# Causal, local and multi-query attention as one interleaved program

## The chip, the cores and the metric

The kernel runs on one core of a Trainium2 chip. TensorE (PE) multiplies matrices into PSUM, which has eight banks of 512 float32 a partition here; VectorE (DVE), ScalarE (ACT) and GpSimd (POOL) do the element work, and SyncE (SP) issues the transfers. Each engine works off its own list of instructions in order and waits for others by semaphores. The metric is device microseconds of one execution.

## What is computed

Four sequences of 512 tokens of width 128 pass two blocks. Cut to what matters:

```python
xn = layernorm(x)
x = x + causal_attention(xn, Wq, Wk, Wv) + two_layers(xn)      # block 0
xn = layernorm(x)
x = x + multi_query_attention(xn) + gated_ffn(xn)              # block 1

def two_layers(x):          # twice, over 2 x 1024 of the same width; 8 heads of 64
    qkv = shift(x) @ wqkv; q, k = rotary(l2norm(q) * qs), rotary(l2norm(k) * ks)
    x = x + local_attention(q, k, v) @ wo      # windows of 64, each with the one before
    h = layernorm(shift(x)) * g + b
    return x + (a * gelu(g2)) @ w2 + b2        # a, g2 = split(h @ w1 + b1)
```

Here the 4 x 512 tokens go through the two layers as they come, sequence by sequence. Multi-query attention has 8 query heads on one key and value head of 128, and the gated part uses integer weights divided by 127. Products that need float32 accuracy are split: a high and a low part of each operand (type fp32r), three matmuls for one (`split_matmul`).

## The kernel before

It is three programs, one behind the other, with a barrier between. `attention_block` (causal) normalises the four sequences, transposes them, and makes causal attention of one job per sequence, tiles of 128 queries. `windowed_block` runs the two layers: a step is one layer of one sequence, 8 steps; a unit is four heads of a step, 16 units; each unit has four tiles (two windows of two head pairs). `attention_block` again, not causal, does multi-query attention, 32 jobs (8 heads of 4 sequences) of four tiles each, with the gated feed-forward part between.

In each program, the order is made from a table of times per kind of item (`L0_AT`, `WIN_AT`, `L1_AT`), repeated per tile or unit; each engine walks the sorted items (`windowed_block` shifts kinds per engine). Items of a tile: S (scores on TensorE, maximum on VectorE), E (exponential with row sums, ScalarE), I (reciprocal on VectorE, weights times it on GpSimd), TR (transposes on TensorE, then copies of the transposed weights), AV (product with the values), O or WO (output), and for local units QK (projection, squares on ScalarE, rotation and sums on VectorE), NORM, NA (the norms applied on GpSimd), QT (transposes of queries and keys), VP (values). A step ends with LT (transposes of the shifted rows), LS and LN (statistics, normalisation), LB, G and A (the feed-forward products) and W2.

PSUM: each program has banks of its own. The local one has two for scores (`scores`), two for transposed weights (`wT_ps`) and a ring of four for the rest; the multi-query one two, two, a ring of two and one each for the value product and the summed output (`o_ps`, `y_ps`). In a ring, TensorE's next job takes the next bank and waits until ScalarE and VectorE have read what the job before in that bank left (`Ring.before`). Weights of the second block are loaded and split at the start of the third program (two parts of them earlier).

Of the kernel before, what the change touches and what calls it, by code (L numbers as in the profile page):

```python
# [29 lines left out]
RSQRT_MAGIC = float(0x5F3759DF)  # L51


def f32(ap):

    return ap.bitcast(F32)


class Ring:

    def __init__(self, banks, order, act_order, dve_order):
        self.banks = banks
        self.order = order
        self.at = {job: j for j, job in enumerate(order)}
        self.act = {job: j + 1 for j, job in enumerate(act_order)}  # L70
        self.dve = {job: j + 1 for j, job in enumerate(dve_order)}

    def bank(self, job):
        return self.at[job] % self.banks

    def filled(self, job):
        return self.at[job] + 1

    def before(self, job):

        j = self.at[job] - self.banks
        return self.order[j] if j >= 0 else None
# [3 lines left out]

# [5 lines left out]

def chained(eng, sem, count):
# [9 lines left out]

# [9 lines left out]
def project_qk(nc, ps, keep, l, b, i, u):  # L113

    wh, wl = layer_w(keep["w_h"], l)[0], layer_w(keep["w_l"], l)[0]
    c = (u % 2) * 2 * P
    tok = slice(i * P, (i + 1) * P)
    return split_matmul(nc, ps, (keep["hh"][:, b, tok], keep["hl"][:, b, tok]),
                        (wh[:, 0:2, c:c + 2 * P], wl[:, 0:2, c:c + 2 * P]))


def rotate_on_dve(nc, ps, keep, l, i):

    heads = ps.rearrange("p (m h d) -> p m h d", m=2, h=4)
    cos = keep["tables"][:, l, 0, :, i, :].unsqueeze(2).to_broadcast([P, 2, 4, DH])
    nc.vector.tensor_tensor(keep["rot_a"][:, i % 2, :].rearrange("p (m h d) -> p m h d", m=2, h=4),  # L126
                            heads, cos, ALU.mult)
    H2 = DH // 2
    for half in range(2):
        o, f = half * H2, (1 - half) * H2  # L130
        sin = keep["tables"][:, l, 1, :, i, o:o + H2].unsqueeze(2).to_broadcast([P, 2, 4, H2])
        out = keep["rot_b"][:, i % 2, :].rearrange("p (m h d) -> p m h d", m=2, h=4)
        last = nc.vector.tensor_tensor(out[:, :, :, o:o + H2], heads[:, :, :, f:f + H2], sin, ALU.mult)
    return last


def sum_squares(nc, keep, u, i):

    return nc.vector.tensor_reduce(keep["sumsq"][:, u % 2, 8 * i:8 * i + 8],
                                   keep["sq"][:, i % 2, :].rearrange("p (h d) -> p h d", d=DH), AX_X, ALU.add)  # L140


def norm_part(nc, link, keep, u, part):

    v, y, t = keep["sumsq"][:, u % 2, :], keep["norm_inv"][:, u % 2, :], keep["newton"][:]
    if part == 0:
        link(nc.vector.scalar_tensor_tensor(v, v, NORM_FLOOR, v, ALU.max, ALU.max))  # L150
        link(nc.vector.tensor_scalar(y.bitcast(I32), v.bitcast(I32), 1, None, ALU.logical_shift_right))
        link(nc.vector.tensor_scalar(y.bitcast(I32), y.bitcast(I32), -1.0, RSQRT_MAGIC, ALU.mult, ALU.add))
    link(nc.vector.scalar_tensor_tensor(t, y, -0.5, y, ALU.mult, ALU.mult))
    link(nc.vector.scalar_tensor_tensor(t, t, 1.0, v, ALU.mult, ALU.mult))
    return nc.vector.scalar_tensor_tensor(y, t, 1.5, y, ALU.add, ALU.mult)  # L155


def add_rotation(nc, keep, i):

# [12 lines left out]

# [1413 lines left out]
```

## Time and profile before

| | |
|---|---|
| median of 3 runs | 841.22 us (839.85 to 843.07) |
| the profiled execution | 843.54 us, its span 841.8 us |
| TensorE (PE) | 726.9 us busy, 86% |
| VectorE (DVE) | 675.1 us, 80% |
| ScalarE (ACT) | 521.9 us, 62% |
| GpSimd (POOL) | 455.7 us, 54% |
| mean granted clock of TensorE | 0.951 of full speed |

Matmuls are pipelined, so that TensorE's busy time holds the tail of each; the distance of two starts tells what one costs in a row. Full speed of its clock is 2.4 GHz, the other level 1.2.

### The profile page before, as it was taken

The page shows a single profiled execution, that of the slowest core. Times are in us where ns is not written, and L with a number is a line of the kernel's source. Part 1 is how long each engine was busy: PE and PEld are TensorE (multiplying, and loading weights), DVE is VectorE, ACT ScalarE, POOL GpSimd, SP SyncE. Part 2 cuts the span into 40 slices and gives each one's busy share as a digit, 9 for nine tenths or more (in the row PEclk, how much of TensorE's full clock was granted, in tenths as well). Part 3 has the DMA queues.
Part 4 walks back from the last instruction along what each step waited for, and adds up shares of the span by engine and source line. Part 5 has one row for each costly group of instructions (what it writes and reads, how often), then busy time and mean ns, then how long its engine had stood idle before and what let it go on. Part 6 is the DMA issues. An engine that isn't in the chain of part 4 may idle for free. (4 is left out here: it accounts for less than half of the span.)

```text
span 841.8 us, 15484 instructions
## 1 busy us (share of the span) xinstructions
PE 726.9 (86%) x4832; PEld 593.1 (70%) x4832; DVE 675.1 (80%) x1591; ACT 521.9 (62%) x1407; POOL 455.7 (54%) x420
## 2 busy tenths in 40 slices
PE   2678689797997979879798746999999999999997
PEld 1466577676776767767677524888887888788886
DVE  6886798999888988888995544987788778877875
ACT  2554677676776768666576323677666756775663
POOL 5576576586665676756663433454435434443441
PEclk9889999999899999989899977999999999999999
DMA  5010000000000010010000001000000000000000
GB/s 160 26 52 27 19 20 21 20 19 21 2 20 19 20 34 2 20 34 20 20 14 8 19 0 57 0 1 1 1 14 1 1 1 14 1 2 1 14 1 14
DMA packets 13984, 15.60 MB, mean 19 GB/s; under 512 B 1616, under 2 KB 12368, under 8 KB 13904
## 3 DMA queue, kind: packets, MB, share of 16 engines
q1 hardware_dynamic: 13904, 14.61, 6.1%
q8 instruction: 41, 0.67, 0.3%
q14 instruction: 39, 0.32, 0.1%
HBM read 7.26 MB, written 1.05 MB: 10 GB/s over the span
## 5 line engine op out<-in xcount | busy, mean ns | idle before, releaser
L433 POOL TENSOR_TENSOR l_weights<-l_weights,l_inv 128x512 f32<-128x512 f32 (+3 forms) x144 | 145.8, 1014 | 172.8 <-DVE l_inv L692 172.8
L699 DVE TENSOR_TENSOR l_WL<-l_wT_ps,l_WH 128x512 fp32r<-128x512 f32 (+3 forms) x144 | 95.3, 662 | 52.3 <-ACT l_WH L510 51.9
L510 ACT CAST l_WH<-l_wT_ps 128x512 fp32r<-128x512 f32 (+3 forms) x144 | 82.1, 570 | 74.4 <-PE l_wT_ps L829 74.1
L160 POOL TENSOR_TENSOR rot<-rot_a,rot_b 128x512 f32<-128x512 f32 x64 | 81.5, 1284 | 56.7 <-PE win_bank L1391 48.4
L520 ACT ACTIVATE l_weights<-l_scores,l_negmax 128x512 f32<-128x512 f32 (+3 forms) x144 | 97.8, 679 | 18.9 <-DVE l_negmax L685 18.6
L685 DVE TENSOR_REDUCE l_negmax<-l_scores 128x1 f32<-128x512 f32 (+3 forms) x144 | 95.2, 662 | 3.5 <-PE l_scores L90 1.4
L1200 ACT ACTIVATE win_weights<-win_scores,win_negmax 128x128 f32<-128x128 f32 x256 | 90.9, 375 | 7.0 <-DVE win_negmax L1342 6.6
L1111 POOL TENSOR_TENSOR win_weights<-win_weights,win_inv 128x512 f32<-128x512 f32 x64 | 66.7, 1042 | 44.9 <-DVE win_inv L1356 44.9
L829 PE MATMUL l_wT_ps<-ident,l_weights 128*128 128x128 f32 x552 | 84.6, 274 | 0.6 <-POOL l_weights L433 0.6
L829 PEld LDWEIGHTS l_wT_ps<-ident,l_weights 128*128 128x128 f32 x552 | 69.1, 142 | 18.6 <-POOL l_weights L433 1.8
L168 POOL TENSOR_TENSOR rot<-rot,norm_inv 128x512 f32<-128x512 f32 x64 | 65.7, 1057 | 15.4 <-DVE norm_inv L155 15.4
L1485 PE MATMUL win_scores<-win_KT,win_QBD 128*128 128x128 f32 x512 | 68.5, 277 | 0.0
L1485 PEld LDWEIGHTS win_scores<-win_KT,win_QBD 128*128 128x128 f32 x512 | 63.2, 194 | 0.8
L88 PE MATMUL l_o_ps<-l_WH,l_VH 128*128 128x512 f32 (+2 forms) x144 | 59.9, 416 | 0.8 <-ACT l_oT L485 0.8
L88 PE MATMUL l_scores<-l_KH,l_QH 128*128 128x512 f32 x128 | 56.0, 438 | 5.0 <-ACT l_weights L520 5.0
L90 PE MATMUL l_o_ps<-l_WH,l_VL 128*128 128x512 f32 (+2 forms) x144 | 56.3, 391 | 0.0
L89 PE MATMUL l_o_ps<-l_WL,l_VH 128*128 128x512 f32 (+2 forms) x144 | 56.1, 390 | 0.0
L1200 ACT ACTIVATION_READ_ACCUMULATOR win_weights<-win_scores,win_negmax 128x1 f32 x256 | 54.5, 213 | 0.0
L126 DVE TENSOR_TENSOR rot_a<-win_bank,tables 128x512 f32<-128x512 f32 x60 | 41.1, 685 | 16.5 <-PE win_bank L90 11.4
L1350 DVE COPY win_wT<-win_wT_ps 128x512 f32<-128x512 f32 x64 | 43.5, 679 | 13.4 <-PE win_wT_ps L1466 13.3
L88 PE MATMUL win_bank<-w_h,hh 128*128 128x256 f32 (+1 forms) x124 | 51.4, 414 | 1.1 <-PEq L345 1.1
L1157 ACT CAST win_OTH<-win_bank 128x256 fp32r<-128x256 f32 x64 | 24.1, 376 | 44.9 <-PE win_bank L1407 44.0
(200 smaller groups left out, 2039.4 us busy)
## 6 DMA issues: line engine op xcount, KB each, us to landing
win_V<-win_V SPq DMA_DIRECT2D x32, 192.0 KB, 3.0
l_raw<-l_w_all_in SPq DMA_DIRECT2D x6, 519.0 KB, 3.7
x_tok<-l_x_in SPq DMA_DIRECT2D x4, 256.0 KB, 3.5
out_dram<-l_out_tok SPq DMA_DIRECT2D x4, 256.0 KB, 2.3
tables<-l_w_all_in SPq DMA_DIRECT2D x2, 288.0 KB, 3.3
l_int_w<-l_w_int_in SPq DMA_DIRECT2D x1, 576.0 KB, 4.9
l_tab<-l_rotary_in SPq DMA_DIRECT2D x1, 512.0 KB, 4.7
l_raw<-l_w_all_in SPq DMA_DIRECT2D x1, 512.0 KB, 4.0
```

Source lines behind the costliest of these rows:

```text
L88: nc.tensor.matmul(out, lh, rh, start=start, stop=False)
L160: return nc.gpsimd.tensor_tensor(keep["rot"][:, i, :], keep["rot_a"][:, i % 2, :], keep["rot_b"][:, i % 2, :], ALU.add)
L168: return nc.gpsimd.tensor_tensor(r, r, k, ALU.mult)
L433: nc.gpsimd.tensor_tensor(w, w, inv[:, T % 8:T % 8 + 1].to_broadcast([P, n]), ALU.mult)\
L510: nc.scalar.copy(WH[:, j % 2, 0:n, i * P:(i + 1) * P], wT_ps[:, T % 2, 0:n * P].rearrange("p (k q) -> p k q", q=P))\
L520: nc.scalar.activation(weights[:, T % NP, 0:n], scores[:, T % 2, 0:n], ACT.Exp, bias=negmax[:, T % 8:T % 8 + 1], accum_out=rowsum[:, T % 8 ...
L685: nc.vector.tensor_reduce(negmax[:, T % 8:T % 8 + 1], scores[:, T % 2, 0:n], AX_X, ALU.max, negate=True).then_inc(max_ready, 1)
L699: nc.vector.tensor_tensor(WL[:, j % 2, 0:n, i * P:(i + 1) * P], wT_ps[:, T % 2, 0:n * P].rearrange("p (k q) -> p k q", q=P), f32(WH[:, j % ...
L829: last = nc.tensor.transpose(wT_ps[:, T % 2, k * P:(k + 1) * P], weights[:, T % NP, k * P:(k + 1) * P], ident[:])
L1111: nc.gpsimd.tensor_tensor(w, w, k, ALU.mult).then_inc(weights_ready, 1)
L1200: last = nc.scalar.activation(weights[:, T % NP, c * P:(c + 1) * P], scores[:, T % 2, c * P:(c + 1) * P], ACT.Exp, bias=negmax[:, T % 8, c ...
L1485: last = nc.tensor.matmul(scores[:, T % 2, c:c + P], QBD[:, u % 2, p, 2 * t + w, :, :].rearrange("p h q -> p (h q)"), KT[:, u % 2, p, k0:k ...
```

## The change

The three programs become one. Each engine has one list for the whole kernel, written out letter by letter (`ORDER`; capital letters are items of causal and multi-query attention, small ones of the local steps; `Plan` turns them into items). Local steps of one sequence stand between causal tiles, later between multi-query tiles: the first queries of multi-query attention are the 404th of TensorE's 968 items, the last product of the last local step the 692nd. All buffers are shared: three slots for weights instead of three or four per program, one buffer for token rows, one set of stages for weights.

Seven of the eight PSUM banks form one ring for all items, scores and transposes too, and the string `BANKS` gives the banks in strict rotation 0 to 6; the eighth sums the output of multi-query attention (`y_ps`). An item of TensorE so waits for the readers of the item seven before it in that ring.

Some work changes form. Transposed local weights are copied by ScalarE, not VectorE. Queries and keys are transposed by tile of 128 tokens, all four pieces into one bank, and copied in three smaller pieces. Statistics and normalisation of a step read PSUM directly. The value product and the output projection of multi-query attention go in halves of 256 queries. The gated part's low halves are made on GpSimd. The output projection of a local step goes by unit, two additions where there was one. The shifted rows are no longer copied to a buffer of their own: ScalarE writes the high part straight from `xresT` and VectorE the low part, in two halves of 64 partitions each, and LT is eight products of 64 columns with the identity. Weights come in twelve parts, cast by ScalarE, split by VectorE (three) and GpSimd; the second block's weights come in five parts through `tables` while local steps run.

```diff
+RB = 7
+NP = 3
+NQB = 4
...
+ORDER = {
+    "PE": (
+        "NVQKqqpqpqSSSNRpSQKRpRSRNttqOqSVZSRtSqQRsKtqRSRsNrsvrsOvVZtrtqSqvtrqSRvstRqswQKRpSprtsvqtrqtsqvrtqvS"
...
+BANKS = (
+    "0123456012345601234560123456012345601234560123456012345601234560123456012345601234560123456012345601"
...
+class Plan:
+    def __init__(self):
+        self.orders = {}
+        for engine, text in ORDER.items():
+            todo = {code: iter(self.items_of(engine, code)) for code in CODES}
+            self.orders[engine] = [next(todo[code]) for code in text if code in CODES]
...
-        return self.at[job] % self.banks
-        j = self.at[job] - self.banks
-        return self.order[j] if j >= 0 else None
+        self.banks = [int(c) for c in BANKS if c in "0123456"]
+        self.old = {}
+        last = {}
+        for x, k in zip(self.order, self.banks):
+            self.old[x] = last.get(k)
+            last[k] = x
+        return self.banks[self.at[job]]
...
-        scores = psum("scores", [P, 2, 4 * P])
-        wT_ps = psum("wT_ps", [P, 2, 4 * P])
-        bank = psum("bank", [P, RB, 512])
+        bank = ctx.enter_context(nc.psum_tensor("bank", [P, RB, 512], F32))
+        y_ps = ctx.enter_context(nc.psum_tensor("y_ps", [P, 512], F32))
...
-                        nc.vector.tensor_copy(wT[:, T % 2, :], wT_ps[:, T % 2, :]).then_inc(wT_copied, 1)
+                        nc.scalar.copy(wT[:, T % 2, :], ps).then_inc(act_used, 1)
...
-                        src = ps.rearrange("p (w q) -> p w q", w=NW)
-                        nc.scalar.copy(QBD[0:64, u % 2, p, :, 0, :], src[0:64])
-                        nc.scalar.copy(QBD[64:128, u % 2, p, :, 1, :], src[64:128]).then_inc(act_used, 1)
+                        src = ps[:, 0:2 * P].rearrange("p (c w q) -> p c w q", c=2, w=2)
+                        nc.scalar.copy(QBD[0:64, n % NQB, :, :, 0, :], src[0:64])
+                        nc.scalar.copy(QBD[64:128, n % NQB, :, :, 1, :], src[64:128])
+                        nc.scalar.copy(KT[:, u % 2, :, i * P:(i + 1) * P],
+                                       ps[:, 2 * P:4 * P].rearrange("p (c t) -> p c t", c=2)).then_inc(act_used, 1)
...
-                            last = nc.vector.scalar_tensor_tensor(h_tok[:, i, :], h_tok[:, i, :], mv[:, i, 0:1],
-                                                                  rstd[:, i:i + 1].to_broadcast([P, P]),
-                                                                  ALU.subtract, ALU.mult)
+                            last = nc.vector.tensor_scalar(h_tok[:, i, :], ps[:, i * P:(i + 1) * P], mv[:, i, 0:1],
+                                                           rstd[:, i:i + 1], ALU.subtract, ALU.mult)
...
-                        link(nc.vector.scalar_tensor_tensor(hid[:], silu_g[:, (b * FC + c) % 2, :], 0.5,
-                                                            bank[:, ring.bank(item), :], ALU.mult, ALU.mult))
-                        link(nc.vector.tensor_copy(HH[:, c, :], hid[:]))
-                        nc.vector.tensor_tensor(HL[:, c, :], hid[:], f32(HH[:, c, :]), ALU.subtract)\
-                            .then_inc(dve_used, 1)
+                        nc.vector.scalar_tensor_tensor(HH[0:m, k, :], ps[0:m], scale, gl[0:m, k, :], op, ALU.mult)\
+                            .then_inc(HH_ready, 1)
+                        dve.wait_ge(HH_ready, n_act_done[item])
+                        nc.vector.scalar_tensor_tensor(gl[0:m, k, :], ps[0:m], scale, gl[0:m, k, :], op, ALU.mult)\
+                            .then_inc(dve_used, 1)
...
+                        nc.gpsimd.tensor_tensor(HL[0:m, k, :], gl[0:m, k, :], f32(HH[0:m, k, :]), ALU.subtract)\
+                            .then_inc(hid_ready, 1)
...
-                        q0 = min(P * k, N - 2 * P) if causal else 0
-                        last = split_matmul(nc, o_ps[:, q0:N], (VH[:, b % 2, k, :], VL[:, b % 2, k, :]),
-                                            (WH[:, j % 2, k, q0:N], WL[:, j % 2, k, q0:N]),
-                                            start=k == 0, stop=k == NI - 1)
-                        if k == NI - 1:
-                            last.then_inc(o_ready, 1)
+                            for k in range(NI):
+                                last = split_matmul(nc, ps[:, 0:H], (VH[:, k, :], VL[:, k, :]),
+                                                    (WH[:, hf % 2, k, :], WL[:, hf % 2, k, :]),
+                                                    start=k == 0, stop=k == NI - 1)
...
-                        ins = split_matmul(nc, y_ps[:], (wo_c(w_h, h), wo_c(w_l, h)),
-                                           (OH[:, j % 2, :], OL[:, j % 2, :]), start=h == 0, stop=h == NQ - 1)
-                        ins.then_inc(out_proj_done, 1)
+                        split_matmul(nc, y_ps[:, (hf % 2) * H:(hf % 2 + 1) * H], (w_h[:, o], w_l[:, o]),
+                                     (OH[:, hf % 2, :], OL[:, hf % 2, :]), start=first, stop=y_last[b] == item)\
+                            .then_inc(y_done, 1)
...
-                            last = nc.tensor.transpose(ps[:, i * P:(i + 1) * P], h32[:, i * P:(i + 1) * P], ident[:])
+                            nc.tensor.matmul(ps[:, o:o + 64], xresT[:, b, 1 + o:1 + o + P], ident[:, 0:64],
+                                             start=True, stop=True)
+                            last = nc.tensor.matmul(ps[:, o + 64:o + P], xresT[:, b, o:o + P], ident[:, 64:P],
+                                                    start=True, stop=True)
...
+                        for k in range(2):
+                            c = 2 * (u % 2) + k
+                            last = split_matmul(nc, ps, (LWH[l][1][:, c, :], LWL[l][1][:, c, :]),
+                                                (OTH[:, k, :], OTL[:, k, :]), start=k == 0, stop=k == 1)
...
+                def load_last(n):
+                    if n == 0:
+                        sp.wait_ge(dve_used, ring.dve[("wQK", U // 2 - 1, NI - 1)])
+                    else:
+                        sp.wait_ge(lw_low, n)
+                    dst, _, src, ints = lw_parts[n]
+                    k = src.shape[1]
+                    nc.sync.dma_start(stage[:, 0:k].bitcast(I32) if ints else stage[:, 0:k], src).then_inc(lw_loaded, 16)
```

The start of TensorE's list. Before, behind the keys' projection (`l_xh` and `l_xl` by `l_wqk`), the normalised tokens of the next sequence are transposed and the first causal scores follow:

```order
L88 MATMUL l_bank<-l_xh,l_wqk_h 128x512
L89 MATMUL l_bank<-l_xl,l_wqk_h 128x512
L90 MATMUL l_bank<-l_xh,l_wqk_l 128x512
L725 MATMUL l_bank<-ident,l_xn_tok 128x128 x4
L845 MATMUL l_scores<-l_KH,l_QH 128x256
L846 MATMUL l_scores<-l_KH,l_QL 128x256
L847 MATMUL l_scores<-masks,ident_bf 128x128
```

Now, at the same place, the first local projection of queries and keys (`hh` and `hl` by `w_h` and `w_l`) stands behind it:

```order
L217 MATMUL bank<-xh,wqk_h 128x512
L218 MATMUL bank<-xl,wqk_h 128x512
L219 MATMUL bank<-xh,wqk_l 128x512
L217 MATMUL bank<-w_h,hh 128x512
L218 MATMUL bank<-w_l,hh 128x512
L219 MATMUL bank<-w_h,hl 128x512
```

The local projections moved from behind all causal work to a place ahead of the first causal scores.

TensorE where local steps end and multi-query attention begins, before: the last W2 (`win_HH` by `w_h`), the block change (two branches), then the keys' projection (`hh` holds the normalised tokens by then):

```order
L89 MATMUL win_bank<-win_HL,w_h 128x512
L90 MATMUL win_bank<-win_HH,w_l 128x512
L1040 UNCONDITIONAL_BRANCH
L704 UNCONDITIONAL_BRANCH
L88 MATMUL l_bank<-hh,w_h 128x512
L89 MATMUL l_bank<-hl,w_h 128x512
L90 MATMUL l_bank<-hh,w_l 128x512
```

Now, in the middle of the list, a piece in which both run (`weights` and `WH` multi-query transposes and value product in halves, `wT` by `V` the local value product, `hh` by `w_h` a local projection, `KH` by `QH` multi-query scores, `h_tok` a step's normalised rows):

```order
L1114 MATMUL bank<-ident,weights 128x128 x4
L1246 MATMUL bank<-wT,V 64x64 x8
L217 MATMUL bank<-w_h,hh 128x512
L218 MATMUL bank<-w_l,hh 128x512
L219 MATMUL bank<-w_h,hl 128x512
L217 MATMUL bank<-KH,QH 128x512
L218 MATMUL bank<-KL,QH 128x512
L219 MATMUL bank<-KH,QL 128x512
L1275 MATMUL bank<-ident,h_tok 128x128 x4
L217 MATMUL bank<-WH,VH 128x256
L218 MATMUL bank<-WL,VH 128x256
```

What stood on two sides of a block change stands item by item between each other, each in the next bank of the one ring.

## Rows read from the trace of the kernel before

**Rows 1.** Busy microseconds (instructions) per stretch, clock, DMA share, GB/s, by windows.
```profile
core 0: us, PE busy (x) PEld busy (x) DVE busy (x) ACT busy (x) POOL busy (x), PEclk, DMA share, GB/s
0.00:79.00 79.00, 48.67 (x232) 38.79 (x232) 60.34 (x161) 36.50 (x85) 50.82 (x54) 0.89 0.23 70
79.00:472.00 393.00, 336.40 (x2840) 277.41 (x2841) 340.04 (x840) 268.27 (x832) 254.82 (x226) 0.95 0.07 19
472.00:509.00 37.00, 20.76 (x98) 14.41 (x96) 14.52 (x35) 6.80 (x12) 9.08 (x8) 0.78 0.00 1
509.00:550.00 41.00, 35.69 (x167) 28.32 (x168) 31.43 (x62) 23.90 (x53) 18.90 (x16) 0.90 0.09 30
550.00:830.00 280.00, 278.17 (x1468) 228.77 (x1466) 224.88 (x490) 185.24 (x425) 122.12 (x118) 1.00 0.01 4
```

**Rows 2.** Waits, 79 to 472 us: who waits for whom, us, times, longest.
```profile
PE win_bank L1441 <- DVE win_h_tok L1266: 18.8, 6, 3.1
DVE win_wT L1350 <- PE win_wT_ps L1466: 13.3, 15, 1.2
```

**Rows 3.** Chain of waits at the seam: start us, us, what.
```profile
510.02 4.95 DMA l_int_w<-l_w_int_in
```

**Rows 4.** Timeline of TensorE, steady multi-query part: start us, us, line, tiles.
```profile
646.56 0.60 PE L829 MATMUL l_wT_ps<-ident,l_weights 128*128 128x128 f32 x4
646.91 0.48 PE L88 MATMUL l_scores<-l_KH,l_QH 128*128 128x512 f32 x1
647.23 0.40 PE L89 MATMUL l_scores<-l_KL,l_QH 128*128 128x512 f32 x1
647.47 0.40 PE L90 MATMUL l_scores<-l_KH,l_QL 128*128 128x512 f32 x1
```

**Rows 5.** Timeline of TensorE, inside a local step.
```profile
252.02 0.39 PE L1479 MATMUL win_scores<-masks,ident_bf 128*128 128x256 bf16 x2 [1.16 <-ACT win_weights L1200]
...
253.06 0.36 PE L88 MATMUL win_bank<-w_h,hh 128*128 128x256 f32 x1
253.26 0.28 PE L89 MATMUL win_bank<-w_l,hh 128*128 128x256 f32 x1
253.38 0.28 PE L90 MATMUL win_bank<-w_h,hl 128*128 128x256 f32 x1
...
255.32 0.69 PE L1407 MATMUL win_bank<-win_wT,win_V 128*64 128x64 f32 x16
255.94 0.38 PE L88 MATMUL win_bank<-w_h,hh 128*128 128x256 f32 x1
```

**Rows 6.** Timeline of TensorE's weight loads, the same place.
```profile
253.38 0.19 PEld L88 LDWEIGHTS win_bank<-w_h,hh 128*128 128x128 f32 x1
```

**Rows 7.** Groups by line and shape: count, busy us, mean ns, idle before.
```profile
L1350 DVE COPY win_wT<-win_wT_ps 128x512 f32<-128x512 f32 x64 | 43.5, 679 | 13.4 <-PE win_wT_ps L1466 13.3
...
L1242 DVE TENSOR_TENSOR win_OTL<-win_bank,win_OTH 128x256 fp32r<-128x256 f32 x64 | 26.7, 417 | 4.6 <-ACT win_OTH L1157 4.6
...
L1266 DVE SCALAR_TENSOR_TENSOR win_h_tok<-win_h_tok,win_mv,win_rstd 128x128 f32<-128x128 f32 x32 | 23.7, 798 | 0.1
...
L638 DVE TENSOR_TENSOR l_OL<-l_o_ps,l_OH 128x512 fp32r<-128x512 f32 x32 | 21.8, 682 | 2.2 <-ACT l_OH L489 2.2
...
L1141 ACT COPY win_KT<-win_bank 128x512 f32<-128x512 f32 x32 | 17.2, 589 | 0.4
...
L578 DVE TENSOR_SCALAR l_xn_tok<-x_tok,l_mv,l_rstd 128x128 f32<-128x128 f32 x28 | 9.9, 418 | 1.2 <-POOL l_rstd L407 1.2
...
L666 DVE TENSOR_TENSOR l_HL<-l_hid,l_HH 128x512 fp32r<-128x512 f32 x12 | 8.3, 693 | 0.4
...
L1249 DVE TENSOR_TENSOR xresT<-win_bank,xresT 128x512 f32<-128x512 f32 x8 | 5.5, 686 | 7.6 <-PE win_bank L90 7.6
```

**Rows 8.** Timeline of the start and of the end, all engines.
```profile
3.46 0.87 DVE L535 BATCH_NORM_STATS2 l_stats<-x_tok 128x6 f32<-128x128 f32 x4 [3.46 <-DMA x_tok<-l_x_in]
...
838.28 0.69 DVE L674 TENSOR_TENSOR l_out_tok<-l_bank,x_tok 128x512 f32<-128x512 f32 x1 [2.80 <-PE l_bank L819]
```

More of the change, by code:

```diff
@@ new lines, with items_of, count @@
+class Plan:
[4 more added lines that the diff above has]
+            self.orders[engine] = [next(todo[code]) for code in text if code in CODES]
+    @staticmethod
+    def items_of(engine, code):
+        kind, items = CODES[code]
+        items = [(kind,) + x for x in items]
+        if engine == "SP" and kind == "wVP":
+            return [x for x in items if x[2] == 1]
+        if kind == "aO" and engine == "DVE":
+            return items[B:]
+        if kind == "aW" and engine in ("DVE", "POOL"):
+            return [x for x in items if (x[1] in W_ON_DVE) == (engine == "DVE")]
+        return items
+    def count(self, engine, kinds):
+        return {item: n + 1 for n, item in enumerate(x for x in self.orders[engine] if x[0] in kinds)}
@@ L73, in bank, with filled @@
     def bank(self, job):
-        return self.at[job] % self.banks
-    def filled(self, job):
-        return self.at[job] + 1
+        return self.banks[self.at[job]]
+    def filled(self, *jobs):
+        return max(self.at[job] for job in jobs) + 1
     def before(self, job):
-        j = self.at[job] - self.banks
-        return self.order[j] if j >= 0 else None
+        return self.old[job]
 def split_matmul(nc, out, lhs, rhs, start=True, stop=True):
@@ L110, in layer_w @@
     return qkv, wo, w1, w2
[L113 to L134, printed above, removed]
@@ L137, in sum_squares @@
[L137 to L155, printed above, removed]
@@ L327, in attention_block @@
[L327 to L343 removed]
+        x_stats = sem("x_stats")
@@ L414, in _ @@
                         n = item[1]
[L416 removed]
+                        pool.wait_ge(w_high, n + 1)
                         low, high, whole = w_parts[n]
[L418 to L425 removed]
@@ L1206, in _ @@
+                        k = chunk_slot[item]
+                        old = chunk_before[item]
+                        if old is not None:
+                            act.wait_ge(hid_ready, n_hid[up_of(old)])
+                        else:
+                            wait_low(act, W_PARTS - 1)
+                        nc.scalar.activation(gl[0:m, k, :], ps[0:m], ACT.Gelu, bias=cols[0:m, s // B, 6 + c:7 + c])\
+                            .then_inc(act_used, 1)
             @block.vector
-            def _(dve):
+            def _(dve_engine):
+                dve = Waits(dve_engine)
@@ L1208, in _ @@
                 link = chained(dve, dve_link, [0])
-                h32_uses = 0
-                for item in order("DVE"):
+                for item in DVES:
                     kind = item[0]
@@ L1255, in _ @@
                         for i in range(NI):
[L1256 to L1270 removed]
+                            dve.wait_ge(h_stats, 2 * NI * s + NI)
```

2062 lines of the change are left out of this document (964 added, 1098 removed), and 24 rows, old and new, of tables (L0_AT, L1_AT, WIN_AT, WIN_SHIFT).

## The prediction

> **What bounds the kernel now.** First the stretches, which group busy time by stage [rows 1]. The reader is to see five pieces: 0 to 79 us causal attention and the first projections, 79 to 472 the local-attention steps, 472 to 509 their thin end, 509 to 550 the start of multi-query attention, 550 to 830 its steady part. In the steady part TensorE is busy 278.2 of 280.0 us at a granted clock of 1.00: it is the bound, VectorE has 224.9. In the long stretch of local attention VectorE is busy 340.0 of 393.0 us (86.5%) and TensorE 336.4 at a clock of 0.95; neither is full. In the two pieces from 472 to 550, 78 us, TensorE is busy 56.5 us, much of it at the lower clock (0.78 and 0.90).
>
> Then the waits of the long stretch [rows 2]: TensorE stands 18.8 us in six waits for the normalised rows of a step, 3.1 us each, VectorE 13.3 us for transposed weights to copy. So the chain inside one step ends last there, and nothing else was queued to fill it. The chain of waits at the seam [rows 3] shows 4.95 us for the integer weights, with all engines behind them.
>
> Last the timeline of TensorE, since its busy time is not its work. In the steady part starts lie 0.23 us apart for 512 columns (647.23 to 647.47), and four transposes cost 0.44: 0.35 to the next start, and 0.09 more than 0.23 for the matmul behind them [rows 4]. With 256 columns the distance is 0.12; one local score tile takes 1.04 (252.02 to 253.06), one local value product 0.62 [rows 5].
>
> From these the work at full clock. Multi-query: one head has 30 matmuls of 512 columns and 4 groups of transposes, 6.97 + 1.76 = 8.73 us; one batch adds 30 such matmuls and 4 groups, 8.73 again; 36 x 8.73 = 314 us. Local attention, per four heads of one step: projections 12 x 0.23 + 12 x 0.12 = 4.2, eight groups of transposes 3.5, four score tiles 4.2, with 0.09 each behind them 4.5, four value products 2.5, output projection 6 x 0.23 = 1.4, half of a step's 27 feed-forward matmuls and two groups of transposes 3.6: 19.8, by 16 is 317; I take 320 for other switches. Causal: 24 matmuls of 512 columns (5.6), 12 groups (5.3), 40 transposes (4.4), 16 score tiles near 0.45 (7), 72 products of 256 columns (8.6): 31. Together 665 us of TensorE against a span of 841.8, so some 177 us are waits, low clock, start and end. VectorE has 675.15 busy [rows 1].
>
> **The change part by part.** *Work moved between engines.* 64 copies of transposed weights leave VectorE for ScalarE: 64 x 0.679 = 43.5 less there [rows 7], and 64 x 0.589 = 38 more on ScalarE, by the copy of the same size in that group. 32 normalisations become a tensor_scalar, (0.798 - 0.418) x 32 = 12 less. The gated unit's 12 low parts (8.3) go to GpSimd, the same number of cheaper copies goes, a second fused product comes: about 5 less. Eight more residual additions cost 8 x 0.686 = 5.5, the output's low part in halves 26.7 - 21.8 = 4.9, the halved low parts of the shifted input near 6 more. VectorE: 675 - 43.5 - 12 - 5 + 5.5 + 4.9 + 6 = 631. ScalarE goes from 521.9 to 560, and to 600 at most if each of 128 half-size copies paid half of 0.589 extra; GpSimd stays near 460. Neither gets near the span.
>
> *Halves.* Value product and output projection of multi-query attention run as two times 256 columns. By rows 5 two of them last 0.24 against 0.23: 480 matmuls more, 5 us at most, taken as 3. Here a rule of the Trainium skill speaks against the change: "TensorE: Matmul & The Clock Gate", section "The mechanism", says a weight load overlaps running matmuls only when they use different row groups. Row and rule differ: the 0.19 us load of 128x128 at 253.38 [rows 6] lies wholly inside matmuls that follow each other by 0.12.
>
> *Tails of the shifted transposes* (64 columns, not in the trace) lie between four transposes, 0.44, and eight products at 0.12, 0.96: taken as 4 us over eight steps. TensorE then has 665 + 3 + 4 = 672.
>
> *Two block changes go*, with their weights' load: the second set of weights is loaded, cast and split while local steps run.
>
> *One order.* What is late next follows from where each engine's list stands when the first multi-query queries are split. VectorE has by then issued all causal items, 52 of 64 local score tiles, 56 of 64 rotations, 12 of 16 output projections and 15 of 24 feed-forward chunks: 0.82 of the local work. Its local work is 340.0 + 14.5 = 354.5 [rows 1], less 43.5 and 12, plus 5.5 and 6: 310; with 60.3 for the causal stage and 5 for the new weights this front is 0.82 x 310 + 60 + 5 = 319 us. TensorE's front is 31 + 0.82 x 324 = 297. So VectorE bounds the front, and TensorE the rest, with 672 - 297 = 375 (VectorE 631 - 319 = 312, 83% of it; in the steady part it has 80%).
>
> How full is the bound engine? In the front VectorE is between the 86.5% of the long stretch (369 us) and 100% (319). The ratio of TensorE's to VectorE's work hardly changes, but the causal tiles fill holes that six waits of 3.1 us leave. I take 90%: 354. In the rest TensorE lies between 278.2/280.0 = 99.4% (377) and the pace of the local stage, 320 us of work in the 430 us from 79 to 509, 74% (504). I take 98%, near the steady row, because five of six jobs there are the same tiles: 383.
>
> *Seven banks in strict rotation* replace two for scores, two for transposes and two to four for the rest. The wait added is that TensorE's job waits for the readers of the job seven before it; behind it stands everything on TensorE, and VectorE and ScalarE starve after that. In the front a job comes each 354/404 = 0.88 us, so a bank is free for six. The longest holder is the step's normalisation, read twice, with a GpSimd power between: the wait of rows 2 shows it 3.1 us late. Between none and 8 x 3.1 = 25 us; below nothing is possible too, as a score no longer waits for one of two banks. It lies inside the two shares above.
>
> *Start and end.* VectorE's first work is at 3.46 us, and the first normalisation chain leaves holes: 6 us. The end: the last addition starts at 838.28 and the span ends at 841.8 [rows 8]; with the copy and transposes ahead of it 5, and 2 more as the last head has no other product behind which to hide: 7.
>
> Sum: 6 + 354 + 383 + 7 = 750 us. The profiled execution took 843.54, its span 841.8, the median of the runs 841.22; the span agrees with the median within 0.1%, so 750 stands.
>
> **The rivals.** *A: the front and the mixed middle keep the local stage's fullness.* For it: ScalarE is loaded too, and local tiles stay in TensorE's list until about 190 us into the rest. Front 369, those 190 us at 86% 221, the last 185 at 98% 189, ends 13: 792.
>
> *B: VectorE and TensorE hardly wait.* For it: the steady part reaches 99.4%; against it: no stretch shows two engines full at once. Front at 98% 326, rest 379, ends 13: 718.
>
> *C: strict rotation couples the streams; slower.* A bank held by a long local job stops multi-query tiles that used to have banks of their own. Then the rest runs at the local stage's pace, 74%, 504 us, and the front at 354.5/430 = 82%, 387: with the ends 904. It decides once the rest takes over 842 - 13 - 369 = 460 us, a fullness under 81%. Against it: when the last local item is through, about half of the multi-query heads are still to come, and their jobs hold a bank for one max, one exponential or one pair of copies only.
>
> *D: weight loads show after all.* 480 added loads of 0.19 us [rows 6], all on TensorE, are 91 us: 841, no change. The sentence of the Trainium skill quoted above would bring this; rows 5 speak against it.
>
> **How the numbers follow.** Forecast 750 with 0.58 (own range 728 to 772), A 0.20, B 0.14, C 0.06, D 0.02. The range from 715 to 800 holds the forecast, A, and most of B, and leaves C and D out. A measurement of this kernel tells about 0.5% from no change. Faster by more than that: forecast, A, B and a little of D, 0.93; within it 0.02; slower 0.05, most of C.
>
> **What would show it.** Right: VectorE's busy time near 631 and ScalarE's near 570; in the first 350 us VectorE about 90% busy; from there TensorE near 98% at clock 1.00; no piece like 472 to 550. Rival A: long waits of TensorE for the normalised rows through the middle. C: waits of TensorE's scores and transposes for VectorE and ScalarE with multi-query tiles at hand. D: distances over 0.2 us between matmuls of 256 columns. The forecast is wrong at its root if VectorE is not the fullest engine of the front, for instance if GpSimd or ScalarE, through the order of their lists, end most waits there.

## The result: slower by 1.9%, and the profile after

The changed kernel takes 857.5 us (853.74 to 861.75), the kernel before 841.74 beside it: a ratio of 1.019, 95% interval 1.0137 to 1.0244. The forecast was 750 us with a range of 715 to 800, so time and sign are both wrong. The profiled execution took 856.52 us, its span is 854.2.

Busy time of the engines, from the page of the changed kernel (share of the span, instructions):

```profile
PE 741.5 (87%) x5432; PEld 632.4 (74%) x5432; DVE 660.8 (77%) x1564; ACT 568.2 (67%) x1589; POOL 459.8 (54%) x429
```

VectorE, 675.2 us before [rows 1], was to come to 631. It came to 661, in a longer span. The next rows are stretches of the changed kernel (columns as in [rows 1]), cut where the first multi-query query job of TensorE starts, at 428.2 us; what lies ahead of that cut was called the front, what lies behind it the rest.

```profile
0.00:428.20 428.20, 334.69 (x2640) 279.48 (x2641) 337.53 (x843) 288.08 (x888) 259.90 (x243) 0.92 0.11 30
428.20:470.00 41.80, 38.11 (x234) 32.69 (x233) 29.38 (x59) 26.21 (x62) 17.12 (x16) 0.87 0.04 10
470.00:650.00 180.00, 174.10 (x1286) 150.01 (x1285) 142.36 (x337) 125.99 (x341) 96.39 (x89) 1.00 0.03 7
650.00:854.00 204.00, 194.56 (x1277) 170.18 (x1275) 151.54 (x325) 127.94 (x300) 86.40 (x83) 0.98 0.02 5
```

The reader is to see that the front took 428 us, not 360 (start and front of the forecast), and that VectorE is busy in 337.5 us of it, 79%, where 90% was forecast and the local stage of before had 86.5% [rows 1]. The rest took 426 us, not 390. The pieces that had hung in [rows 1] between 472 and 550 us are gone, as the forecast said, but the time did not fall.

The steps can be laid side by side with before's: VectorE adds the fifth local step's result at 390.3 us before and at 406.0 after. So with causal attention mixed in, and with the 48 copies that VectorE had made by then taken off it, the same point comes 16 us later. From there to the end it is 452 us before and 448 after.

Who TensorE waits for in the front of the changed kernel (us in all, times, longest), which answers to [rows 2]:

```profile
PE bank L217 <- ACT weights L660: 10.5, 6, 5.6
PE bank L1054 <- DVE tokbuf L794: 10.0, 3, 7.3
PE bank L1103 <- DVE rot_b L951: 8.9, 3, 3.9
PE bank L1246 <- DVE rot_b L951: 7.0, 5, 2.4
PE bank L1229 <- POOL weights L559: 6.2, 6, 3.1
PE bank L1246 <- ACT weights L660: 5.1, 2, 4.6
PE bank L1229 <- DVE WL L887: 5.0, 2, 3.8
```

Most of these pairs make no sense as data. The scores of causal attention (L1103) do not read a local rotation (rot_b), a projection (L217) reads no exponentials, and the transposes of local weights (L1229) do not read the low part of causal weights (WL). They wait for the bank: the job seven before was one that VectorE or ScalarE had not yet read. In before, the longest of these waits were for data (a step's normalised rows). Setting each start of TensorE against the moment when its bank's last reader was done, and counting what goes beyond 0.35 us from the last matmul, gives 73 us behind banks in the whole program, 57 of them in the first 400 us, and 26 for data. The holders are local projections with their rotation (21 us), local score tiles with four exponentials (16), causal and multi-query transposes (13), the rows of a step's normalisation (7).

One such wait, all engines concerned, in the changed kernel (start us, us, engine, line, tiles):

```profile
352.84 0.39 PE L1215 MATMUL bank<-masks,ident_bf 128*128 128x256 bf16 x2
353.07 1.06 PE L1221 MATMUL bank<-KT,QBD 128*128 128x128 f32 x8
358.69 1.12 PE L1246 MATMUL bank<-wT,V 128*64 128x64 f32 x16 [4.56 <-ACT weights L660]
...
352.83 0.59 ACT L733 COPY wT<-bank 128x512 f32<-128x512 f32 x1
357.13 0.37 ACT L660 ACTIVATE weights<-bank,wnegmax 128x128 f32<-128x128 f32 x1 [3.71 <-DVE wnegmax L974]
...
352.74 2.07 DVE L961 TENSOR_SCALAR norm_inv<-sumsq 128x32 int32<-128x32 int32 x1
354.85 0.96 DVE L962 TENSOR_SCALAR norm_inv<-norm_inv 128x32 int32<-128x32 int32 x1
...
356.41 0.69 DVE L974 TENSOR_REDUCE wnegmax<-bank 128x4 f32<-128x512 f32 x1
...
352.69 2.09 POOL L534 TENSOR_TENSOR w_l<-tables,w_h 128x896 fp32r<-128x896 f32 x1 [0.57 <-DVE w_h L835]
354.74 1.04 POOL L559 TENSOR_TENSOR weights<-weights,winv 128x512 f32<-128x512 f32 x1
```

The value product at 358.69 has its transposed weights since 353.42, when the copy (L733) ended. Its bank, by the rotation, is that of a score tile made seven jobs earlier, whose maximum VectorE takes only at 356.41, because the steps of a norm stand ahead of it in VectorE's list; the exponentials end at 358.6. By the semaphore events four other banks had been read by 353.4. TensorE, and all that is queued on it, stands 4.6 us.

### The profile page after: what moved, and what is told of

Read it like the earlier page. It is cut to its first block and busy times, and to the rows that moved or that the text cites. A ratio compares the mean times of both kernels' runs of the same rounds, so it can differ in the third digit from the quotient of the medians.

```text
span 854.2 us, 15754 instructions
## 1 busy us (share of the span) xinstructions
PE 741.5 (87%) x5432; PEld 632.4 (74%) x5432; DVE 660.8 (77%) x1564; ACT 568.2 (67%) x1589; POOL 459.8 (54%) x429
## 5 line engine op out<-in xcount | busy, mean ns | idle before, releaser
L565 POOL TENSOR_TENSOR weights<-weights,inv 128x512 f32<-128x512 f32 (+3 forms) x144 | 144.5, 1010 | 152.5 <-DVE inv L880 151.6
L545 POOL TENSOR_TENSOR rot<-rot,rot_b 128x512 f32<-128x512 f32 x64 | 82.6, 1291 | 90.5 <-DVE rot_b L951 90.3
L653 ACT ACTIVATE weights<-bank,negmax 128x512 f32<-128x512 f32 (+3 forms) x144 | 97.2, 675 | 43.9 <-DVE negmax L873 18.9
L676 ACT CAST WH<-bank 128x512 fp32r<-128x512 f32 (+3 forms) x144 | 82.2, 572 | 56.1 <-PE bank L1114 54.6
L887 DVE TENSOR_TENSOR WL<-bank,WH 128x512 fp32r<-128x512 f32 (+3 forms) x144 | 95.6, 664 | 24.0 <-ACT WH L676 13.8
L660 ACT ACTIVATE weights<-bank,wnegmax 128x128 f32<-128x128 f32 x256 | 91.0, 374 | 28.1 <-DVE wnegmax L974 25.0
L873 DVE TENSOR_REDUCE negmax<-bank 128x1 f32<-128x512 f32 (+3 forms) x144 | 94.7, 660 | 8.9 <-PE bank L1105 4.5
L1114 PE MATMUL bank<-ident,weights 128*128 128x128 f32 x552 | 86.6, 278 | 8.0 <-DVE OTL L987 3.7
L217 PE MATMUL bank<-WH,VH 128*128 128x256 f32 x280 | 82.2, 294 | 2.9 <-DVE WL L887 2.6
L219 PE MATMUL bank<-WH,VL 128*128 128x256 f32 x280 | 80.2, 286 | 0.0
L1246 PE MATMUL bank<-wT,V 128*64 128x64 f32 x1024 | 45.3, 233 | 24.7 <-DVE rot_b L951 7.0
L1246 PEld LDWEIGHTS bank<-wT,V 128*64 128x64 f32 x1024 | 36.4, 141 | 38.8 <-DVE rot_b L951 8.4
L217 PEld LDWEIGHTS bank<-WH,VH 128*128 128x128 f32 x280 | 54.5, 195 | 8.6 <-ACT WH L676 1.8
L217 PE MATMUL bank<-w_h,hh 128*128 128x256 f32 (+1 forms) x128 | 51.9, 406 | 8.8 <-ACT weights L660 4.1
L933 DVE TENSOR_REDUCE sumsq<-sq 128x8 f32<-128x512 f32 x64 | 43.5, 680 | 20.1 <-ACT sq L702 20.0
```

What stands on the lines that cost most here:

```text
L217: nc.tensor.matmul(out, lh, rh, start=start, stop=False)
L219: return nc.tensor.matmul(out, ll, rh, start=False, stop=stop)
L545: nc.gpsimd.tensor_tensor(rot[:, i, :], rot[:, i, :], rot_b[:, i % 2, :], ALU.add)\
L565: nc.gpsimd.tensor_tensor(w, w, inv[:, T % 8:T % 8 + 1].to_broadcast([P, n]), ALU.mult)\
L653: nc.scalar.activation(weights[:, k, 0:n], ps[:, 0:n], ACT.Exp, bias=negmax[:, T % 8:T % 8 + 1], accum_out=rowsum[:, T % 8:T % 8 + 1]).the ...
L660: last = nc.scalar.activation(weights[:, k, c * P:(c + 1) * P], ps[:, c * P:(c + 1) * P], ACT.Exp, bias=wnegmax[:, T % 8, c:c + 1], accum_ ...
```

## Experiments

The theories were four, and the texts number them anew in each group of runs, so they are named here: strict rotation; the fixed lists (no engine bounds the front, but waits that run through four of them, at banks or elsewhere); VectorE (its work bounds the front, as the forecast had it); the shared buffers. Ratios are to the kernel before, run beside each.

**Banks chosen freely.** Only the table of banks differs:

```diff
-    "0123456012345601234560123456...
+    "0123456013261426514023514063...
```

> Only the table of bank numbers differs from the changed kernel: the order of work on each engine is the same, but each job of TensorE takes, of the seven banks, the one whose last occupant was released first in the trace of the changed kernel. Theory 1, strict rotation: TensorE stood some 73 us behind a bank whose occupant, seven jobs back, was still being read, while others were free; with free choice 45 to 70 us of them go and the time falls to 790 to 815 us, the first multi-query queries come at 360 to 390 us instead of 428. Theory 2, the written-out order: the waits are those of four engines that work through fixed lists and show at the banks only because these are asked first; then they move to other waits and the time stays over 840 us. Theory 3, the clock: TensorE runs at 0.76 to 0.97 in the first 500 us and that is the loss; then nothing changes either, and the granted clock of the front stays under 0.95.

Measured: 833.25 us (832.48 to 834.47), 0.9899 (0.9884 to 0.9914). That is 24 us less than the changed kernel, half of what the theory of strict rotation promised and more than the other two allowed, and a little faster than before. The first queries come at 408.0 us:

```profile
0.00:408.00 408.00, 331.94 (x2641) 277.92 (x2642) 335.22 (x834) 283.72 (x880) 255.44 (x238) 0.92 0.11 32
```

Bank waits counted as above fall from 73 to 7 us, but data waits rise from 26 to 77, and the pairs now make sense as data:

```profile
PE bank L1229 <- POOL weights L559: 13.5, 12, 3.5
...
PE bank L1246 <- ACT wT L733: 7.3, 9, 1.6
PE bank L217 <- DVE OTL L987: 6.9, 6, 3.0
```

The pairs are now a tile's own: local transposes (L1229) wait for their weights, a value product (L1246) for the copy of its transposed weights, an output projection (L217) for its low part. So strict rotation costs 24 us, and two thirds of the time that TensorE spends behind banks would have been spent behind something else. The clock of the front stayed at 0.92, which leaves the low clock as a part of what remains, but it had been 0.93 over the first 509 us of before too.

**The streams in series.** Every engine's list gets its multi-query items behind all others, and no line of code changes.

> The seven banks in strict rotation stay; on every engine all multi-query items come behind all causal and local items, each group in its old relative order. Multi-query attention alone then costs about 4 x 81.7 = 327 us. Theory 1, strict rotation: the causal and local part, some 661 - 257 = 404 us of VectorE's work, keeps the 78% at which VectorE ran in the front of the changed kernel, 518 us; with 28 us for start, seam and end 873 us, slower than the changed kernel. Theory 2, the interleaving itself hurts the local steps: without it they return to the 86.5% of the kernel before, 467 us, and the time is about 822 us, faster than the changed kernel.

Measured: 958.76 us (954.2 to 962.34), 1.1388 (1.1342 to 1.1434). Both expectations are far off. Up to the fifth step's result (406.6 us against 406.0) the two kernels run alike, and nearly have to: the first multi-query queries of the changed kernel come at 428 us, so that hardly any multi-query item stands in that stretch in either. The 16 us that are lost there are not owed to them, and whether multi-query items hurt the local steps behind it this run does not tell apart from the lists. Behind it the last three local steps are alone, in lists written for company:

```profile
428.00:576.00 148.00, 100.04 (x654) 80.74 (x653) 66.02 (x165) 60.52 (x187) 49.69 (x44) 0.78 0.03 8
```

TensorE is busy 100 us of 148 at a clock of 0.78. Within this program the interleaving is worth 100 us; what is lost against before lies ahead of it.

**One part undone: the copies of transposed weights back on VectorE.**

```diff
 # ScalarE's list loses 64 items "r", VectorE's gets them where ScalarE had done them
-                        nc.scalar.copy(wT[:, T % 2, :], ps).then_inc(act_used, 1)
+                        nc.vector.tensor_copy(wT[:, T % 2, :], ps).then_inc(dve_used, 1)
```

> Of the changed kernel one part is undone: the 64 copies of transposed local weights run on VectorE again, at the places of its list that answer to where ScalarE did them; the strict rotation stays. VectorE gets 64 x 0.68 = 43 us, some 50 of the copies ahead of the first multi-query queries. Theory 1, VectorE bounds the front as the prediction had it: the front grows by most of 50 x 0.68 = 34 us and the time is 880 to 900. Theory 2, no engine bounds the front, a chain of waits through four lists does: what leaves ScalarE helps as much as what comes to VectorE costs, and the time is 850 to 872.

Measured: 894.23 us (892.53 to 895.06), 1.0622 (1.0598 to 1.0646): 37 us more, as the VectorE theory had it, against the 850 to 872 of the fixed lists, and the first queries come 34.7 us later. This part of the change gains about what the forecast counted for it. But it is not load alone: VectorE's busy time up to the first queries rises by 28.9 us (366.42 against 337.53), less than the stretch does, and its share stays at 79%. TensorE's value product now waits for the copy itself, 18.4 us in nine waits; for ScalarE's copy it waited 4.4 us in three.

```profile
0.00:462.90 462.90, 346.94 (x2641) 289.93 (x2642) 366.42 (x893) 263.90 (x838) 259.19 (x243) 0.88 0.10 28
```
```profile
PE bank L1245 <- DVE wT L981: 18.4, 9, 3.9
```

**A load on one engine, that nobody waits for.** Behind each rotation (on ScalarE: behind each square) small instructions on a tile that nothing reads; TensorE makes a matmul twice in 192 jobs.

```diff
+                        nc.vector.tensor_reduce(idle[:, 0:4], ident[:].unsqueeze(1).to_broadcast([P, 4, P]), AX_X, ALU.max)
# or, on ScalarE, twice
+                            nc.scalar.copy(idle[:], ident[:, 0:64])
# or, on GpSimd, twice
+                            nc.gpsimd.tensor_tensor(idle[:], ident[:, 0:64], ident[:, 0:64], ALU.add)
# or, on TensorE, ahead of the three of a projection or score tile
+        nc.tensor.matmul(out, lh, rh, start=True, stop=True)
```

> The changed kernel, with one more reduction on VectorE behind each of the 64 rotations, over 512 columns of the identity into a tile that nothing reads: about 0.6 us each, 38 us in all, 34 of them in the front. Theory 1, VectorE bounds the front: plus 30 to 40 us, 887 to 898. Theory 2, a chain through all lists: part of it falls into holes, plus 10 to 25 us, 867 to 882. If VectorE has no share in the bound: plus under 8 us.

> The changed kernel, with two small copies (64 columns each, of the identity into a tile that nothing reads) on ScalarE behind each of the 64 squares: about 0.5 to 0.6 us a pair, 32 to 38 us in all. Theory 1, VectorE alone bounds the front: ScalarE is 72% busy there and takes it up in its holes, plus under 8 us. Theory 2, a chain through all lists: plus 10 to 25 us, about as much as the same load on VectorE.

> The changed kernel, with two small sums (64 columns each, of the identity into a tile that nothing reads) on GpSimd behind each of the 64 additions of a rotation: about 0.3 to 0.5 us a pair, 20 to 32 us in all. Theory 1, VectorE alone bounds the front: GpSimd is some 60% busy there, plus under 5 us. Theory 2, a chain through all lists: plus 5 to 20 us although this is the least busy engine.

> The changed kernel with a first matmul of 512 columns made twice (the first is overwritten) in each of the 64 local query and key projections and the 128 multi-query score tiles: 192 x 0.23 = 44 us more for TensorE, 56 of the projections (13 us) ahead of the first multi-query queries, 31 us behind them. Theory 1, the prediction's step: VectorE bounds the front and TensorE the rest; the front grows by under 4 us, the rest by 31, 888 to 893 us. Theory 2, a chain through all lists in the front: TensorE's own work is on it with most of its length, front plus 8 to 13, rest plus 31, 896 to 902 us. If TensorE bounds neither: under 882 us.

Measured: VectorE 868.06 us (866.95 to 872.64), 1.0324 (1.029 to 1.0358); ScalarE 860.78 (860.14 to 863.43); GpSimd 859.3 (853.31 to 859.67); TensorE 880.44 (875.59 to 881.95), 1.0453 (1.0417 to 1.0489). The stretch up to the first multi-query query job, one row of each kernel in that order; it is to be held against 428.20 us and 334.69, 337.53, 288.08 and 259.90 of the changed kernel.

```profile
0.00:438.50 438.50, 339.05 (x2641) 282.67 (x2642) 360.85 (x899) 288.37 (x888) 259.06 (x243) 0.90 0.11 29
```
```profile
0.00:434.20 434.20, 340.04 (x2640) 283.24 (x2641) 338.16 (x843) 307.40 (x1000) 259.41 (x243) 0.90 0.11 30
```
```profile
0.00:428.90 428.90, 339.59 (x2641) 283.26 (x2642) 337.39 (x843) 288.12 (x888) 290.47 (x355) 0.91 0.11 30
```
```profile
0.00:428.00 428.00, 345.60 (x2696) 289.85 (x2697) 336.76 (x843) 288.17 (x888) 259.18 (x243) 0.93 0.11 30
```

23.3 us more of VectorE's busy time lengthen the front by 10.3; 19.3 of ScalarE's by 6.0; 30.6 of GpSimd's by 0.7; 56 more matmuls on TensorE, 13 us by count, by nothing. (Each is one profile; by the medians VectorE's load costs 10.6 us, ScalarE's 3.3, GpSimd's 1.8; the runs of the changed kernel alone spread over 8 us, so ScalarE's is at the edge of what can be told and GpSimd's within the noise.) Neither expectation fits all four: VectorE's 10.6 is at the foot of what the fixed lists were to give and a third of the other, while ScalarE and GpSimd stayed under the fixed lists' numbers, and TensorE's 880 us lies under 882, as was expected if TensorE bounds neither stretch. If VectorE bounded the front, its load would have come through nearly whole. It has the largest say of the four, and less than half: that theory falls, and with it the reading of the copies run as a load, which leaves the other one, a link that comes later in the chain; the waits fit it, no run sets it apart. Behind the cut TensorE's load, 31 us by count, costs some 20, so TensorE has most of the say there, not all. With the added matmuls TensorE's granted clock up to the first queries was 0.93 instead of 0.92, which can have paid for a part of them: the run shows that they cost nothing net there, not that TensorE's own work is off the path.

**No table loads at a step's end.**

```diff
-                        nc.scalar.activation(gl[0:m, k, :], ps[0:m], ACT.Gelu, bias=...
+                        nc.scalar.activation(gl[0:m, k, :], ps[0:m], ACT.Tanh, bias=...
```

> The changed kernel with the hyperbolic tangent in place of the Gelu of the local feed-forward part (the output is not the reference's), a function that ScalarE has at hand beside the exponential: 16 of its 17 loads of a function table, 1.28 us each, go, 20 us, two at the end of each local step. Theory 1: ScalarE, 72% busy in the front, is off the path; under 4 us gained. Theory 2, a chain through all lists: the pairs of loads stand in the exponentials' way at each step's end, and 8 to 20 us go, nearly all in the front.

Measured: 846.44 us (843.42 to 849.16), 1.0059 (1.0034 to 1.0083), 11 us less than the changed kernel, for 20.5 us taken off an engine that is busy 67% of the span. But only 4.3 of them lie ahead of the first queries (423.9 us), against the expectation's "nearly all in the front". The kernel before has 14 such loads beside its first one, so their number explains no difference; the run shows that ScalarE is on the path.

**Two buffers for the squares.**

```diff
-        sq = sb("sq", [P, 4 * P])
+        sq = sb("sq", [P, 2, 4 * P], BF16)
-                            act.wait_ge(sumsq_done, n_sum[item] - 1)
+                            act.wait_ge(sumsq_done, n_sum[item] - 2)
```

> The changed kernel with two buffers for the squares of the projections instead of the one that it shares among all tiles (in half the width, bf16, since the memory is full, so the norms differ a little): ScalarE's square waits for the sum of two tiles before instead of one. VectorE stood 18.3 us in the front until a square was written. Theory 3, fewer and shared buffers are what slows the front: 5 to 15 us gained. Theories 1 and 2: the square is late because its bank and its list are; within 3 us of 857.

Measured: 858.94 us (854.12 to 862.36), 1.0203 (1.016 to 1.0246), no change. VectorE still stands 18.1 us until a square is written (18.3 before the edit). For this buffer the theory falls; the other shared ones were not tried, as the memory is full.

**New lists.** The same instructions on every engine in another order, and free banks, chosen anew for this order:

```diff
# the beginning of TensorE's list
-        "NVQKqqpqpqSSSNRpSQKRpRSRNttqOqSVZSRtSqQRsKtqRSRs...
+        "NQKVqpSpSqSSqRNqRpKQRqSRpqtNOtSRSVZtqSqRsQKRstSR...
```

> The changed kernel with the same instructions on every engine, but other written-out lists, found by trying moves of one item by one to eight places and keeping those that shortened a replay of the program's waits with the durations of its trace; an item stands on average one place from where it stood, a few up to 14. Banks are chosen freely, as in the run with free banks (833.25 us). Theory 2, waits through four fixed lists set the front: with equal work 25 to 45 us go against that run, 788 to 808 us, and VectorE's busy share ahead of the first multi-query queries rises from 82% to 88% or more. Rival: the engines' work with TensorE's low clock is the limit and free banks gave what can be had; within 6 us of 833.

Measured: 808.66 us (804.19 to 809.67), 0.9589 (0.9555 to 0.9624): 25 us less than with free banks alone, 49 less than the changed kernel, faster than both kernels. With equal work the front falls to 391.7 us, in which VectorE is busy 86.4%:

```profile
0.00:391.70 391.70, 326.23 (x2647) 274.57 (x2647) 338.32 (x835) 281.58 (x881) 255.67 (x238) 0.94 0.12 33
391.70:806.00 414.30, 401.51 (x2788) 349.25 (x2786) 321.50 (x730) 280.12 (x709) 204.71 (x191) 0.99 0.02 7
```

The time is 0.7 us beyond the expected 788 to 808, and the 88% were not reached. The last two runs put the loads of VectorE and TensorE on this kernel.

> The kernel with new lists and free banks (808.66 us), with the same added reductions on VectorE as in the earlier run with a load on it: 64 of 0.675 us, some 56 of them ahead of the first multi-query queries, 33 us there after what they overlap. On the changed kernel this cost 10.5 us in all. Theory 2: the less the lists and banks hold the front up, the more VectorE itself decides; plus 15 to 28 us, 824 to 837. Rival: VectorE is no nearer to the bound than before and something else took the banks' place; plus 10 or less, under 820.

> The kernel with new lists and free banks, with the same matmuls made twice as in the earlier run with a load on TensorE: 13 us ahead of the first multi-query queries, 31 us behind them; on the changed kernel this cost 23 us, nearly all behind. Theory 2: ahead of them still under 5 us, since TensorE has its holes there; behind them 20 to 31 us, 829 to 845. If what is left ahead of them is TensorE's own pace, plus 33 to 44, over 842.

Measured: 828.0 us (827.19 to 828.26), 0.9838 (0.9819 to 0.9858), and 833.15 us (831.08 to 834.45), 0.9898 (0.9869 to 0.9927). The stretches up to the first queries, VectorE's load, then TensorE's:

```profile
0.00:409.20 409.20, 326.78 (x2647) 271.38 (x2648) 365.68 (x890) 282.31 (x881) 255.20 (x238) 0.95 0.12 31
```
```profile
0.00:393.80 393.80, 331.52 (x2702) 279.37 (x2703) 336.99 (x834) 281.99 (x881) 254.62 (x237) 0.96 0.12 33
```

27.4 us more of VectorE now lengthen the front by 17.5, 64%, where it was 44% (10.3 of 23.3). The less lists and banks hold it up, the more VectorE decides. TensorE's load costs 2.1 us there and 22.4 behind. By the medians the two cost 19 and 24 us, both inside what the theory of the fixed lists gave.

## Why the prediction was wrong, step by step

- **Stretches and bounds of before.** The rows were read rightly, but "VectorE bounds the front" was concluded from its larger sum of work, 319 us against TensorE's 297, though [rows 1] show no engine full in the local stage (86.5%). The loads show that in the changed kernel 44% of added busy time on VectorE comes through. Neither the larger sum nor the higher share made it the bound.
- **How full is the bound engine: the step that failed.** The floor was 86.5%, the value taken 90%; measured were 79% (80% without the 6 us of the start). "The ratio of TensorE's to VectorE's work hardly changes, but the causal tiles fill holes" was argued, not shown, and no lower end than before's share was allowed, though the one ring and the written lists put new waits into it. What the runs showed in its place: with nearly the same work in the front, free banks raise the share to 82% (335.2 of 408.0 us) and new lists on top of them to 86.4%. That 43.5 us had been taken off VectorE is not the reason: with the copies back on it the share is 79% as well.
- **Seven banks in strict rotation.** The term was 0 to 25 us, and was put inside the fullness. Against free choice it measures 24 us, 20 of them in the front: the size was within the bounds, at their end, and its place in the sum was wrong, because it should have stood beside the front and not in a share that was raised at the same time. The long holder was thought to be the normalisation (8 x 3.1). It holds 7 of 73 us; rotations and score tiles, of which there are 64 each, hold 37.
- **One order.** That the written lists themselves would cost something had no term at all. New lists give 16 us in the front and 9 behind it.
- **VectorE's work.** 661 us instead of 631, 338 of them in the front instead of 319. The sum took whole durations out of a busy time in which an instruction overlaps the next by 0.08 us: VectorE's durations add up to 770.6 us before and 743.0 after, 27.6 less where 44 had been summed, and the busy time fell by only 14.4. The halved low parts of the shifted input were priced at 6 us more than before. They take 15.5 (16 instructions of 0.97 us); before, VectorE made eight copies for that input, 4.9 us, and GpSimd the low parts, so it is over 10 more.
- **TensorE's work.** At the distances that each kind of job shows in the undisturbed rest, an estimate, it is 284 us ahead of the first queries and 385 behind, 669 in all against 672. The total was right, the cut 10 us off. Halves cost what [rows 5] said: 0.12 us apart, two for 0.23. Tails of the shifted transposes: 1.70 us a step, where 0.44 and half a microsecond were taken; 6 us in all.
- **The rest at 98%.** 385 of 419 us, 92%, when 7 us for the end are left out. It starts at a granted clock of 0.87 up to 470 us; new lists give back 9 us, no table loads 6. What the other half is was not settled.
- **Moved copies.** The size came out near: 43.5 us were to leave VectorE, undoing it costs 37. The way there was not the forecast's, which took VectorE's work at full price in the front: added busy time comes through there at 44%, and with the copies back the stretch grew by more than VectorE's busy time did. That the two numbers lie near each other is luck. ScalarE at 568 us and GpSimd at 460 are as forecast; "neither gets near the span" was taken for "neither is on the path", and for ScalarE that was wrong by the run without table loads.
- **Rivals.** C named the mechanism, banks held by long local jobs, and the sign, and got 0.06. It put it into the rest, which was to take 504 us; the rest took 426 and the front 428, so its point of decision (a rest over 460) was never reached. A kept before's fullness and B went above it, and both times were too low. D is excluded by the distance of 0.12.

Laid out: 107 us lie between 750 and 857. Of them 24 are strict rotation and 25 the lists, by runs. The lists were tried with free banks only, so this division holds in that order. The other 58 are only set against the forecast's terms, and their cause stays open: in the kernel with new lists, 32 stand in the front (19 us of VectorE's work more, at 86% instead of 90%) and 25 in the rest, of which 10 are the cut.

## What to carry to other kernels

A busy share of 79 to 86% in a stretch did not make VectorE the bound here. Load an engine with something that nobody waits for and see how much comes through, before counting work taken off it at full price. Where several streams share a ring in fixed order, price the ring by how often and how long the slowest reader of each kind holds a place, and let each job take the place that came free first, which cost nothing here and gave 24 us. A merged order is a part of the work of its own: moving items by one place on average gave here as much again as freeing the banks.

## What the hardware showed that was not expected

VectorE's small steps of a norm last 0.18 us, but 2.07 and 0.96 at 352.74 and 354.85 us in the timeline above: they end at 354.81 and 355.81, just behind GpSimd's instructions, which end at 354.78 and 355.78. Counted over the program (time over the median of the same line, where the end lies within 0.07 us behind one of GpSimd's), that is 18 us in 29 instructions here and 21 in 25 before. The Trainium skill ("SBUF — State Buffer", section "SBUF: two separate sides") states that VectorE, in some kinds of instruction, and GpSimd share a pair of ports under an exclusive lock that the first holds for its whole instruction; the trace agrees. It does not explain the change, but it lengthens the very waits that hold banks.

Transposing the shifted halves in pieces of 64 columns costs 0.22 us a piece, which the trace shows as two records 0.11 us apart, while the records of the value product's 64-column pieces come 0.04 us apart on average. What sets the distance was not tested; the length of the weight load, 0.19 us, does not, as these loads themselves start 0.11 us apart.
